# A conditioned residual and paged attention on one core: destination rows ranked by two reaches per entry, keys finished by quarters, and x loaded behind the condition weights

## What was changed

Six things are done together.

1. The ranks. For every pair of entries that name the same block, of which one follows the other, a table holds two reaches: how far from the block's start, and how far from its end, the following entry's rows cover it. The maximum over entries of three such columns (`taken`, `of_entry`) gives the representative and the two reaches of each entry, and PE spreads three columns instead of two to the rows. A row then compares its offset with the two reaches (`lost`). The 128 x 768 tiles `beats` and `later` are gone.
2. The positions come from PE: DVE multiplies two selection matrices by the lengths (`kv_picked`), and two products spread them over the partitions (`ps_pos`, `ps_kv`). DVE does all of the position work ahead of the condition's transpose, and ACT no longer makes `posf`.
3. SP loads x and the weights only after `wsel_here`, the landing of the condition rows. The Q weights, the key numbers (`cst3`) and W_o go behind the store of the tail blocks. The norm scales move from ACT's queue to SP's.
4. The first product's eight tiles go to eight banks in two halves, with the entry product between them, and the pick product behind; ACT copies each half when it is done.
5. Keys are turned, normed and scaled in quarters of two tiles, and POOL scatters two tiles when their quarter is done. The main blocks' ranks (`same_m`, `idx_rep`) come behind the last quarter.
6. POOL clears `Pt` and fills `ones` and the table of reaches with memsets ahead of its first gather; ACT loads Sqrt's table right behind the sine by an operation on one column.

The core of the diff:

```diff
@@ sync
             sp.dma_start(kv_col[:, :], kv_len.rearrange("(b a) -> b a", a=1)).then_inc(l_kvcol, 16)
-            sp.dma_start(spread_kv, consts[0:B, where["spread_kv"]]).then_inc(l_spread, 16)
+            sp.dma_start(spread, consts[0:B, 0:SPREAD_COLS]).then_inc(l_spread, 16)
+            sp.wait_ge(wsel_here, 16)
             for g in range(2):
                 sp.dma_start(x_sb[:, half(g), :], x_rows[:, half(g), :]).then_inc(l_x[g], 16)
             sp.dma_start(wqkv_sb[:, :, H * HD:], wqkv_rows[:, :, H * HD:]).then_inc(l_wkv, 16)
-            sp.dma_start(wqkv_sb[:, :, 0:H * HD], wqkv_rows[:, :, 0:H * HD]).then_inc(l_wq, 16)
+            sp.dma_start(nscale[:, 1, :], every_partition(k_scale, HD)).then_inc(l_scale, 16)
+            sp.dma_start(nscale[:, 0, :], every_partition(q_scale, HD)).then_inc(l_scale, 16)
             sp.wait_ge(tails_here, 16)
             sp.dma_start(tail_image, KVt[0:NE, :]).then_inc(tails_stored, 16)
+            sp.dma_start(wqkv_sb[:, :, 0:H * HD], wqkv_rows[:, :, 0:H * HD]).then_inc(l_wq, 16)
+            sp.dma_start(cst[:, second - lead:], consts[:, second:]).then_inc(l_cst3, 16)
             sp.dma_start(wo_sb[:, :, :], w_o.rearrange("(k p) n -> p k n", p=P)).then_inc(l_wo, 16)
@@ gpsimd
+            nc.gpsimd.memset(Pt[:, :, :, :, :].rearrange("p s g u k -> p (s g u k)"), 0.0).then_inc(pad_zero, 1)
+            nc.gpsimd.memset(ones[:, :], 1.0).then_inc(ones_done, 1)
...
             for j in range(NQ):
-                if j % HALF == 0:
-                    pool.wait_ge(newk_done, j // HALF + 1)
                 if j % 2 == 0:
+                    pool.wait_ge(newk_done, j // 2 + 1)
                     pool.wait_ge(newv_done, j // 2 + 1)
@@ scalar
-            act.dma_start(kv_row[:, :], every_partition(kv_len, B)).then_inc(l_kvrow, 16)
             act.dma_start(cst[:, first - lead:second - lead], consts[:, first:second]).then_inc(l_cst2, 16)
-            act.dma_start(cst[:, second - lead:], consts[:, second:]).then_inc(l_cst3, 16)
-            act.dma_start(nscale[:, 0, :], every_partition(q_scale, HD)).then_inc(l_scale, 16)
-            act.dma_start(nscale[:, 1, :], every_partition(k_scale, HD)).then_inc(l_scale, 16)
...
             nc.scalar.activation(trig[:, :, :, :], ang[:, :, :, :], ACT.Sin).then_inc(trig_done, 1)
-
-            act.wait_ge(x1T_ps, QB)
+            nc.scalar.activation(warm[:, :], const("eps"), ACT.Sqrt)
             for g in range(2):
+                act.wait_ge(x1T_ps, QB * (g + 1))
...
-            for k in range(2):
-                split_kv(k)
-            root(ssk, 0, k_ss_done, k_rms_done)
-            for k in range(2, 4):
-                split_kv(k)
-            root(ssk, 1, k_ss_done, k_rms_done)
+            for k in range(NQ // 2):
+                split_kv(k)
+                tiles = slice(2 * k, 2 * k + 2)
+                act.wait_ge(k_ss_done, k + 1)
+                nc.scalar.activation(ssk[:, tiles, :], ssk[:, tiles, :], ACT.Sqrt, bias=const("eps"),
+                                     scale=1.0 / HD).then_inc(k_rms_done, 1)
@@ vector, the ranks of the entries
-            link(nc.vector.tensor_reduce(rep_of[0:NE, 2:3], same_m[0:NE, 2, :], X, ALU.max))
...
+            link(nc.vector.scalar_tensor_tensor(
+                taken[:, 1:3, :], entry_b[0:NE, :].rearrange("p (a n) -> p a n", a=1).to_broadcast([NE, 2, NE]),
+                blk_f[0:NE, 2:3], reach_of[0:NE, :, :, :].rearrange("p w b e -> p w (b e)"), ALU.is_equal, ALU.mult))
+            link(nc.vector.tensor_reduce(of_entry[:, :], taken[:, :, :], X, ALU.max))
@@ vector, the ranks of the rows
-            link(nc.vector.tensor_tensor(later[:, :, :], entries(entry_b[:, :]), per_tile_entry(own[:, 0, :]),
-                                         ALU.is_equal))
-            link(nc.vector.tensor_tensor(later[:, :, :], later[:, :, :], beats[:, :, :], ALU.mult))
-            step(nc.vector.tensor_reduce(lost[:, :], later[:, :, :], X, ALU.max))
+            step(nc.vector.tensor_tensor(lost[:, 0, :], own[:, 1, :], off_f[:, :], ALU.add))
+            step(nc.vector.scalar_tensor_tensor(lost[:, 1, :], own[:, 2, :], float(BLOCK - 1), off_f[:, :],
+                                                ALU.add, ALU.subtract))
...
+            link(nc.vector.tensor_scalar(lost[:, 0, :], lost[:, 0, :], float(BLOCK), BIG, ALU.is_ge, ALU.mult))
@@ vector, a quarter of the keys
+            def rotate_keys(k):
+                dve.wait_ge(newv_done, k + 1)
...
+                nc.vector.tensor_reduce(ssk[:, tiles, :], sqk[:, tiles, :, :], X, ALU.add).then_inc(k_ss_done, 1)
                 sync()
+                step(nc.vector.tensor_tensor(rk1[:, at, :, :, :], rk1[:, at, :, :, :], rk2[:, at, :, :, :], ALU.add))
+                dve.wait_ge(k_rms_done, k + 1)
+                link(nc.vector.reciprocal(ssk[:, tiles, :], ssk[:, tiles, :]))
...
+                ).then_inc(newk_done, 1)
```

More of the change, by code:

```diff
@@ L58 @@
     "spread_kv": 3 * P,
+    "spread_j": P,
+    "pick_j": NQ,
+    "pick_b": B,
     "slot_off": 3,
@@ L65 @@
     "eps": 1,
+    "unit_t": 1,
+    "entry": 1,
+    "three": EN,
     "eye32": C,
-    "entry_from": NE,
-    "entry_key": NE,
-    "row_key": NQ,
-    "three": EN,
-    "unit_t": 1,
     "ident": P,
-    "ones": P,
+    "pick_je": NQ * EN,
     "same_i": P,
-    "pick_je": NQ * EN,
     "entry_no": NE,
@@ L99, in constants @@
     c[:B, where["spread_kv"]] = (np.arange(B)[:, None, None] == batch_at[None]).reshape(B, -1)
+    c[:B, where["spread_j"]] = (np.arange(B)[:, None] % QB == p[None, :] // QUAD)
+    c[:B, where["pick_j"]] = (np.arange(B)[:, None] // QB == np.arange(NQ)[None, :])
+    c[:B, where["pick_b"]] = np.eye(B)
     c[:, where["slot_off"]] = np.stack([p % MS - MS, p % MS - MS, p % EN], axis=1)
@@ L114, in constants @@
     c[:, where["ident"]] = np.eye(P)
-    c[:, where["ones"]] = 1
     c[:, where["same_i"]] = (p[:, None] // EN % QB == p[None, :] // QUAD)
@@ L351, in build @@
         image_rows = tail_image.rearrange("n (o f) -> (n o) f", f=KV)
+        sizes = list(CONST_COLS.values())
+        lead, first, second = (sum(sizes[:n]) for n in (LEAD_CONSTS, FIRST_CONSTS, SECOND_CONSTS))
         KT_ACT = (0, 2, 4, 6)
@@ new lines, in _ @@
+            link(nc.vector.tensor_copy(kvr_f[:, :, :], kvr_i[:, :, :]))
+            dve.wait_ge(ones_done, 4)
+            dve.wait_ge(l_cst2, 16)
+            step(nc.vector.tensor_scalar(follows[:, :], const("entry_no", slice(0, NE)), const("entry", slice(0, NE)),
+                                         None, ALU.is_gt))
+            step(nc.vector.tensor_scalar(reach_of[:, 0, :, 0], kvr_f[:, 0, :], -1.0, float(BLOCK), ALU.mult, ALU.add))
+            step(nc.vector.tensor_copy(reach_of[:, 1, :, 2], kvr_f[:, 0, :]))
@@ new lines, in _ @@
+            step(nc.vector.tensor_tensor(
+                e_hot[:, :, :], own_e[:, :].rearrange("p (j a) -> p j a", a=1).to_broadcast([P, NQ, EN]),
+                const("three").rearrange("p (a e) -> p a e", a=1).to_broadcast([P, NQ, EN]), ALU.is_equal))
+            for par in range(2):
+                rows = slice(64 * par, 64 * (par + 1))
+                step(nc.vector.tensor_scalar(lo[rows, :], kvr_f[rows, 0, par:B:2], const("unit_t", rows), 1.0,
+                                             ALU.add, ALU.add))
+                step(nc.vector.tensor_scalar(first_key[rows, :], kvr_f[rows, 1, par:B:2], -float(BLOCK),
+                                             float(WINDOW), ALU.mult, ALU.add))
@@ new lines, in _ @@
+            sync()
+            step(nc.vector.tensor_tensor(
+                reach_of[0:NE, :, :, :].rearrange("p w b e -> p w (b e)"),
+                reach_of[0:NE, :, :, :].rearrange("p w b e -> p w (b e)"),
+                follows[:, :].rearrange("p (a n) -> p a n", a=1).to_broadcast([NE, 2, NE]), ALU.mult))
+            step(nc.vector.tensor_scalar(hi[:, :], lo[:, :], float(WINDOW - 1), None, ALU.add))
+            link(nc.vector.tensor_tensor(lo[:, :], lo[:, :], first_key[:, :], ALU.max))
@@ new lines, in _ @@
+            nc.vector.scalar_tensor_tensor(idx_dest[:, :], lost[:, 0, :], -float(BLOCK), dest_f[:, :],
+                                           ALU.add, ALU.add).then_inc(idx_dest_done, 1)
+            for k in range(NQ // 2):
+                rotate_keys(k)
+            dve.wait_ge(blk_main_here, 32)
+            step(nc.vector.tensor_scalar(idx_rep[0:NE, 2:3], of_entry[:, 0:1], -1.0, None, ALU.add))
+            link(nc.vector.tensor_copy(blk_f[:, 0:2], blk_i[:, 0:2]))
+            for h in range(2):
+                step(nc.vector.scalar_tensor_tensor(same_m[:, h, :], entry_b[:, :], blk_f[:, h:h + 1],
+                                                    const("entry_no"), ALU.is_equal, ALU.mult))
```

301 lines of the change are left out of this document (129 added, 172 removed).

## The computation

```python
w = weights[conditions]
x = x + einsum('bct,bcd->bdt', x, w)
q, k, v = ...                      # x times Wq, Wk, Wv, split into heads
q, k = rope(rms(q), pos), rope(rms(k), pos)      # pos = kv_lens + t
blk = take_along_axis(block_tables, pos // 16, axis=1)
k_blocks = k_blocks.at[blk, :, pos % 16, :].set(k)
v_blocks = v_blocks.at[blk, :, pos % 16, :].set(v)
k_all, v_all = k_blocks[block_tables], v_blocks[block_tables]
allowed = (kpos <= pos) & (kpos > pos - 128)
x = x + (softmax(where(allowed, q @ k_all * scale, -inf)) @ v_all) @ Wo
```

## The kernel as it stood

| | us |
|---|---|
| median of 3 runs | 125.88 (125.13 to 126.81) |
| the profiled execution | 125.12 |
| its span, first to last instruction | 122.3 |
| PE, DVE, ACT, POOL busy | 85.2, 79.0, 73.0, 42.9 |

### One profiled run, no edit

How to read it: one execution, slowest core, us unless ns; L and a number is a source line. 1 busy time by engine, 2 the same in 40 slices (tenths; PEclk the granted TensorE clock), 3 DMA queues, 4 the chain that set the end, 5 groups by cost and what they waited for, 6 DMA issues and landing times.

```text
span 122.3 us, 3271 instructions
## 1 busy us (share of the span) xinstructions
PE 85.2 (70%) x1226; PEld 68.9 (56%) x1226; DVE 79.0 (65%) x300; ACT 73.0 (60%) x229; POOL 42.9 (35%) x54
## 2 busy tenths in 40 slices
PE   0400099349999984990006977599999999999981
PEld 0400099347888874990006944377676676776760
DVE  0101999978999609993100565878888888888611
ACT  0099980160282999329001389998888868888410
POOL 0381300330004887072000004475754557564400
PEclk9999999999999999999755599999999999999998
DMA  2695397699998232149968499544444510110111
GB/s 36 190 348 171 84 252 182 193 257 315 414 425 356 107 122 80 48 107 252 230 227 214 86 179 125 122 83 82 82 81 87 125 58 5 43 51 0 48 43 43
DMA packets 12992, 18.21 MB, mean 149 GB/s; under 512 B 1830, under 2 KB 11976, under 8 KB 12383
## 3 DMA queue, kind: packets, MB, share of 16 engines
q1 hardware_dynamic: 10736, 8.18, 28.8%
q0 software_dynamic: 1328, 9.30, 23.8%
q10 hardware_dynamic: 912, 0.53, 1.5%
HBM read 14.87 MB, written 4.46 MB: 158 GB/s over the span
## 4 chain that ended last, share of the span: by engine, by line
DVE 24%; DMA 21%; PE 20%; ACT 14%; POOL 11%; issue 9%; POOLq 0%; ACTq 0%; DVEq 0%
ACT Pm L585 13%; DMA KVm<-tail_image,idx_rep 10%; DMA KT<-cond_w,cond_col 7%; POOL Pm L459 5%; PE bank L891 5%; PE bank L954 4%; DVE Sm L842 3%; POOL tail_image L443 3%; DMA tail_image<-newkv,idx_dest 3%; PE bank L1045 3%; POOL Pt L465 2%; PE bank L992 2%; DVE rsum L849 2%; DVE x L862 2%; PE bank L951 2%
## 5 line engine op out<-in xcount | busy, mean ns | idle before, releaser
L585 ACT ACTIVATE Pm<-Sm,nmax 128x176 f32<-128x176 f32 x64 | 27.5, 430 | 5.9 <-DVE nmax L842 5.5
L459 POOL TENSOR_TENSOR Pm<-Pm,rsum 128x512 f32<-128x512 f32 x16 | 16.6, 1039 | 35.3 <-DVE rsum L849 35.3
L842 DVE CUSTOM_DVE_ANT_0 Sm<-bank,mask,q_scale_rows 128x176 f32<-128x176 f32 x64 | 21.8, 397 | 1.7 <-PE bank L980 1.3
L891 PE MATMUL bank<-wqkv_sb,x1T 128*128 128x256 f32 x64 | 16.6, 428 | 0.0
L891 PEld LDWEIGHTS bank<-wqkv_sb,x1T 128*128 128x128 f32 x64 | 13.9, 220 | 2.4
L954 PE MATMUL bank<-cst,KVm 128*128 128x128 f32 x32 | 6.3, 354 | 12.5 <-DMA KVm<-tail_image,idx_rep 10.1
L881 PE MATMUL bank<-wcd,x_sb 32*128 32x32 f32 x128 | 7.1, 396 | 11.0 <-DVE wcd L644 11.0
L443 POOL DMA_INDIRECT tail_image<-newkv,idx_dest x8 | 8.5, 1058 | 14.8 <-ACT newkv L530 12.7
L881 PEld LDWEIGHTS bank<-wcd,x_sb 32*128 32x128 f32 x128 | 6.9, 327 | 11.0 <-issue 11.0
L954 PEld LDWEIGHTS bank<-cst,KVm 128*128 128x128 f32 x32 | 5.0, 183 | 13.9 <-issue 10.5
L980 PE MATMUL bank<-KT,QT 32*64 32x176 f32 x256 | 11.5, 333 | 0.8 <-DVE KT L359 0.7
(11 more groups left out here) (137 smaller groups left out, 168.2 us busy)
## 6 DMA issues: line engine op xcount, KB each, us to landing
V<-KVm SPq DMA_DIRECT2D x32, 64.0 KB
tail_image<-KVt SPq DMA_DIRECT2D x1, 1536.0 KB, 7.6
x_sb<-x SPq DMA_DIRECT2D x2, 512.0 KB, 7.6
out<-x SPq DMA_DIRECT2D x8, 128.0 KB, 1.7
tail_values<-KVt SPq DMA_DIRECT2D x1, 768.0 KB, 6.4
V<-tail_values SPq DMA_DIRECT2D x4, 192.0 KB, 5.1
wqkv_sb<-w_qkv SPq DMA_DIRECT2D x2, 256.0 KB, 10.0
cst<-consts ACTq DMA_DIRECT2D x1, 340.0 KB
```

The lines of the kernel that those rows point to most:

```text
L459: nc.gpsimd.tensor_tensor(Pm[:, u % 3, :, 0:WINDOW], Pm[:, u % 3, :, 0:WINDOW], inverse.to_broadcast([P, G, WINDOW]), ALU.mult).then_inc(n ...
L585: nc.scalar.activation(Pm[:, u % 3, g, :], Sm[:, u % 2, g, :], ACT.Exp, scale=-1.0, bias=nmax[:, u, g:g + 1], accum_out=esum[:, u, g:g + 1 ...
L842: nc.vector.tensor_tensor_reduce(Sm[:, u % 2, g, :], ps_S[g][:, 0:KEYS], mask[:, u, :], q_scale_rows[:, u, g:g + 1], 3e38, ALU.add, ALU.mi ...
L891: last = nc.tensor.matmul(to[:, j, :], x1T[:, 2 * k + j, f, :], wqkv_sb[:, f, columns], start=(f == 0), stop=(f == 1))
```

## Forecast, written ahead of the run

The last scatter's landing was taken to set the time. Landing at 42.8 instead of 51.26 takes 8.4 us off 125.12, giving 116.7; with the runs' median 0.76 above that execution, the forecast is 116.8 us, range 113.8 to 120.5.

## Timing with the edit

New time over old: 0.939, so faster.

The changed kernel takes 116.69 us (median of four runs, 115.94 to 117.54) where the kernel before, on the same chip, takes 125.5 (four runs, 123.58 to 126.81): 0.939 times the time, 95% interval 0.923 to 0.954. The profiled execution took 115.94 us with a span of 113.8, 8.5 us under the span of 122.3 before.

What follows compares the result with a forecast made beforehand.

Steps and rivals of the forecast that it cites:

- (a): Start: x held behind the condition weights, position work ahead of their transpose; transpose at 9.8, first product 13.65, 1.9 us earlier.
- (b): DVE's 128x768 rank work before the projections goes, PE no longer stands still: projections start at 21.8 against 27.19, 5.4 us.
- P: The time at which the projections start on PE: 27.19 us before, 21.8 forecast.
- (d): Tail gather lands at 20.3, its store at 28.2; behind main gathers, last scatter lands at 42.8, not 51.26; POOL alone 42.0.
- (c): DVE's key work and POOL's scatters by quarters: first scatter 29.5, last 38.5, which is 9.3 us before 47.78.
- Rival 2: Five scatters on POOL slowed 0.5 us each beside DVE's key work: last landing 44.6, time 118.5 us; chance 0.12.
- rival 1: Tail gather comes no earlier, since x competes: store at 30.4, everything behind 2.5 us later, 119.2 us; chance 0.17.
- (e): Q weights and key numbers behind the tail store, there by 34 to 36; main ranks and memsets moved too: no cost.
- Rival 5: Q becomes the bound if key numbers land after 45.9: slower, at 50 by 4 us, 129 us; chance 0.03.
- rival 3: Q ends closer to the second gather's landing, key transposes run at 2.4 GHz: 2 us saved, 114.7 us; chance 0.14.

Runs made afterwards that it cites:

- the run by halves: Changed kernel, but POOL waits for two quarters of the keys before the first and fifth scatter, DVE still by quarters: 116.38 us against 117.26.

## Looking back

### Why the prediction was right, and where only its sum was

The forecast of 116.8 us against 116.69 measured is right in sign, size and main mechanism: the last scatter's landing came 7 us earlier, and the rest followed. Two of its terms were off, in opposite directions, so that the number came out to 0.1 us is luck. That the earlier landing carries the gain is read from the rows on both sides. No experiment undoes enough of the change to bring the old landing back, and how the 7 us divide among its six parts stays open.

(a) *x after the condition weights*: the transpose came at 9.63 (forecast 9.8), with no DMA as its releaser, the first product at 13.43 (13.65); the condition weights took 3.0 us (3.48 taken). But the reason was half wrong. The same transpose time came without holding x back, so that wait is not what the 1.9 us come from. They need the position work's new place and a landing ahead of its end at 9.7, and what gives the latter is not shown.

(b) *Ranks by two reaches*: P at 21.72 (forecast 21.8), no gap on PE in front of it. P was sized rightly, but it enters the sum only through POOL, and in (d) the forecast gave the transfers the last word, 0.8 us behind POOL. The runs show at least 1.4 us of room there. With the rank work back and P 1.9 us later, the last landing came no later.

(c) *Keys by quarters*: first scatter 29.29 (29.5), last 38.73 (38.5). The 1.8 us by which it brings the first scatter forward are worth nothing in time, as the run by halves shows. Rival 2, the scatters slowed beside DVE, came to 1.12, 1.06 and 1.20 us in three of eight where 0.97 is the rule, 0.5 us in all, and inside the same room; with x at once none of the eight took more than 1.02. The Trainium skill's rule ("SBUF — State Buffer", the "DVE blocks DMA" trap) may stand behind these three; the trace bears out 0.23 us of it at most for one scatter, and it did not decide here.

(d) *What the transfers allow*: this is the term that was too good. The tail's gather landed at 20.69 and its store at 28.35 (20.3 and 28.2 forecast; rival 1 is out), but the last scatter at 44.27 instead of 42.8. I had charged 1 us for the weights and constants among the main gathers. Out of that stretch they give 1.3 us (with Q's weights, W_o and the key numbers early) to 1.9 (with x at once as well); W_o, which stood there before the change too, is among them. So the charge was 0.3 to 0.9 us too small at most, 0.15 came with the store, and the rest of the 1.5 us is not traced.

(e) *Moved at no cost*: wrong. I had the key numbers there by 34 to 36 us, from the 13.5 us of W_o; they came at 39.0, after 17.4 us. W_o had stood alone behind the store; the key numbers had Q's weights ahead of them too, and both took their turns packet by packet beside 16 KB packets. Rival 5's mechanism thus came true in small: from the first distance to the end of Q it took 20.8 us (19.15 estimated; the 1.6 us more are those of Q's products at the lower level), and Q ended 2 us after the gather. The rival's price (129 us) needed a landing past 45.9, which it missed by 7 us.

*The term that made up for it* is rival 3. I had taken the key transposes at the lower level, with PE idle for some 6 us. They ran at 1.94 and 1.49 us, and 1.9 of the 2 us of that rival came at the first scores; the loop, with its slow stretch, took 0.7 of it back. The late Q was itself what kept PE at work until 56 us. So steps (e) and rival 3 are one thing: the experiments with the key numbers early remove the first error and with it the gain, and only together with work for PE does a gain come out (115.1 against 117.2 in the medians, 1.1 us by the ratios).

The sum by the measured terms: 7.0 (second gathers) + 0.3 (their first half's landing) + 1.9 (transposes at full clock) - 0.7 (loop) = 8.5 us, where the forecast had 8.4 from the first term alone. This is the sum of the two profiled executions; the interval of the ratio allows 5.7 to 9.7 us of 125.5.

### What to carry to other kernels

When a change speeds up the producers of a transfer, work out what the transfers alone allow and stop counting there: here POOL's last scatter could go out 1.4 us later and land no later. A small load that was sent here while large gathers ran was priced by its packets and by those issued ahead of it on its queue, not by its bytes; one that feeds a chain should go before them. Where PE waits for a transfer, look at the granted clock before shortening what it does meanwhile: an early finish gave nothing here until PE was kept at work up to the transfer's end.

### What was not expected of the hardware

88 KB took 17.4 us and 256 KB 18.9 us on SP's queue, behind a store of 1536 KB and beside POOL's gathers, at about one packet for each of POOL's (215 to 208). About a microsecond in when those gathers' packets began went with Q's weights landing at 33.4 or at 40.2 us. And 7.07 us of products that nothing reads made a kernel 1.4 (by the ratios) to 1.8 us (by the medians) faster, by leaving the granted clock at the upper level for the transposes behind them.
